# Softmax sums by adding transfers, and values two rounds behind the scores

## The edit

Values of a block are computed two rounds after its scores, ahead of the scores of the round. The probabilities (float32, `pf`) stay in buffers by group: two for the first, one each for the second and third. Once the first two groups are masked, a GpSimd queue adds the second group to the first by a transfer, then folds the upper 256 queries' columns of each head onto the lower ones, then adds the third group. The 512 columns that result are split into bf16 parts, and two sets of matmuls with ones, one for each part, give the sums, 64 rows for each head. Values go in two tiles of 64 rows. The copies between strips and their addition are gone. The splits of projections are put at places of the round by an estimated time, the attention has one round more, one raw weight buffer is gone, and the late weights are loaded in quarters.

```diff
-                        for strip in range(4):
+                        for h in range(2):
...
                             e.matmul(
-                                pv[32 * strip:32 * strip + 32, p0:p0 + m],
-                                vt[:, v0 + lhs:v0 + lhs + 32], probs[n % 2][:, c0:c0 + m],
+                                pv[64 * h:64 * h + 64, p0:p0 + m],
+                                vt[:, v0 + lhs:v0 + lhs + 64], probs[n % 2][:, c0:c0 + m],
...
-            for j, col in SUMMED:
+            e.wait_ge(s_zl, n + 1)
+            for sums in (zsh, zsl):
                 for h in range(2):
-                    for k, probs in enumerate((ph, pl)):
-                        strip = 64 * h + 32 * k
-                        c0 = FROM[j] + h * WIDE[j] + col
-                        ins = e.matmul(
-                            pv[strip:strip + 32, 256:512], ones[:, 0:32],
-                            probs[n % 2][:, c0:c0 + 256], start=False, stop=(j == 2),
-                            tile_position=(0, strip), skip_group_check=True)
+                    ins = e.matmul(
+                        pv[64 * h:64 * h + 64, 256:512], ones[:], sums[:, 256 * h:256 * h + 256],
+                        start=False, stop=(sums is zsl), tile_position=(0, 64 * h),
+                        skip_group_check=True)
...
-        for n in range(NB + 1):
+        for n in range(NB + 2):
+            if n >= 2:
+                weigh(n - 2)
             if n < NB:
                 scores(n)
-            if n >= 1:
-                weigh(n - 1)
...
# ScalarE, exponential(n, j)
-            if g >= 2:
-                e.wait_ge(s_p, g - 1)
+            if n >= 1 and j >= 1:
+                e.wait_ge(s_p, 3 * n - 2 + j)
+                e.wait_ge((s_za, s_zf)[j - 1], 16 * n)
+            if n >= 2 and j == 0:
+                e.wait_ge(s_zl, n - 1)
...
+        def block_sums_hi(n):
+            if n >= 1:
+                e.wait_ge(s_pv, n)
+            e.wait_ge(s_zf, 16 * (n + 1))
+            ident_act(by_head(zsh), part(pfa[n % 2], 0)).then_inc(s_zh, 1)
+
+        def inverse_sums(n):
             if n >= 1:
                 e.wait_ge(s_clo, n)
             e.wait_ge(s_pv, n + 1)
-            for strip in range(2):
-                to, of = 32 * strip, 32 * (strip ^ 1)
-                ident_act(cn[to:to + 32, :], pv[of:of + 32, 256:512]).then_inc(s_zx, 1)
...
+            e.activation(cn[:], pv[:, 256:512], AF.Ln, bias=0.0, scale=1.0).then_inc(s_rz, 1)
...
# VectorE
+        def block_sums_lo(n):
             if n >= 1:
-                e.wait_ge(s_clo, n)
-            e.wait_ge(s_pv, n + 1)
-            for strip in range(2, 4):
-                to, of = 32 * strip, 32 * (strip ^ 1)
-                e.tensor_copy(cn[to:to + 32, :], pv[of:of + 32, 256:512]).then_inc(s_zy, 1)
-
-        def add_sums(n):
-            e.wait_ge(s_zx, 2 * n + 2)
-            e.wait_ge(s_zy, 2 * n + 2)
-            e.tensor_tensor(cn[:], pv[:, 256:512], cn[:], op=ALU.add).then_inc(s_zs, 1)
+                e.wait_ge(s_pv, n)
+            e.wait_ge(s_zh, n + 1)
+            sub(by_head(zsl), part(pfa[n % 2], 0), by_head(zsh)).then_inc(s_zl, 1)
...
# GpSimd
+        def add_groups(n):
+            sums = part(pfa[n % 2], 0)
+            e.wait_ge(s_mask, 2 * n + 2)
+            e.wait_ge(s_p, 3 * n + 1)
+            e.dma_start(out=pfa[n % 2][:], in_=pfb[:], accum_op=ALU.add).then_inc(s_za, 16)
+            e.wait_ge(s_za, 16 * (n + 1))
+            e.dma_start(out=sums, in_=part(pfa[n % 2], 1), accum_op=ALU.add).then_inc(s_zb2, 16)
+            e.wait_ge(s_zb2, 16 * (n + 1))
+            e.wait_ge(s_exp, 3 * n + 3)
+            e.dma_start(out=sums, in_=by_head(pfc), accum_op=ALU.add).then_inc(s_zf, 16)
...
# SyncE
-                for dst, src in zip((wf_hi, wf_lo), wf_scr):
-                    e.dma_start(out=dst[:], in_=src).then_inc(s_wfin, 16)
+            if WF_IN <= n < WF_IN + 4:
                 e.wait_ge(s_pj, last_of(("K", NC - 1), ("Q", NC - 1)))
+                load_quarter(n - WF_IN, (wf_hi, wf_lo), wf_scr, s_wfin)
```

More of the change, by code:

```diff
@@ L25 @@
 LEAD = 2
-NRAW = 4
+NRAW = 3
 NEARLY_O, NEARLY_N, NEARLY_X = 5, 3, 2
@@ L32 @@
 WO_IN = NB - 10
+WF_IN = NB - 5
 NSLOT = NT + 3
@@ L47 @@
 )
-MASKED = ((128, 512, 0), (0, 128, 384))
+MASKED = ((128, 512, 0), (0, 128, 256))
 WIDE = (512, 512, 256)
 FROM = (0, 1024, 2048)
-SUMMED = ((0, 0), (0, 256), (1, 0), (1, 256), (2, 0))
 PADS = (0, 1, NP - 2, NP - 1)
@@ L83, in first_use @@
     kind, c, i = ev
-    last = NB - 10 + i + LEAD if c == NC - 1 else NB
+    last = NB - 9 + i + LEAD if c == NC - 1 else NB
     if kind == "K":
@@ L88, in first_use @@
         return min(last, 8 * c + 2 * i)
-    return 16 * c + max(0, (i - 4) // 2) + 1
+    return 16 * c + max(0, (i - 4) // 2) + 2
 def last_use(ev):
@@ L97, in last_use @@
         return 8 * c + 2 * i + 1
-    return 16 * c + 8 + min(7, i // 2) + 1
+    return 16 * c + 8 + min(7, i // 2) + 2
 def previous(ev):
@@ L145, in plan @@
 def plan():
-    chunks = spread() + [[]]
+    chunks = spread() + [[], []]
     made = {ev: k for k, r in enumerate(chunks) for ev in r}
-    weights = [[] for _ in range(NB + 1)]
-    load = [0.0] * (NB + 1)
+    weights = [[] for _ in range(NB + 2)]
+    load = [0.0] * (NB + 2)
     def put(ev, k, us):
@@ L185, with stations @@
 CHUNKS, WEIGHTS = plan()
+def stations():
+    at = [[[] for _ in PLACES] for _ in range(NB + 3)]
+    for n, r in enumerate(CHUNKS):
+        us = 3.6 if n >= 2 else 1.9
+        for ev in r:
+            us += PE_US.get(ev[0], 0.5)
+            k = next((k for k, p in enumerate(PLACES) if k and p >= us), None)
+            if ev is r[-1] and (k is None or len(r) > 2):
+                k = None
+            if k is None:
+                at[n + 1][0].append(ev)
+            else:
+                at[n][k].append(ev)
+    return at
+PLACES = (0.0, 5.6, 6.6, 7.4, 8.4, 9.0, 9.7, 10.4)
+SPLIT_AT = stations()
 PJ = {ev: n for n, ev in enumerate(FIRST + [ev for r in CHUNKS for ev in r])}
@@ L203 @@
 X_LATE = X_ORDER[4 + len(FIRST):]
[L204 to L208, removed]
+X_AT = [X_LATE[3 * n:3 * n + 3] for n in range(NB + 2)]
+O_AT = {NB - NEARLY_O + t + 1: t for t in range(NEARLY_O)}
+Q_AT = {NB - 2: 0, NB: 1}
+N_AT = {NB - NEARLY_O + t + 2: t for t in range(NEARLY_N)}
 def last_of(*kinds):
@@ L243, in build_nc @@
     mask_c = nc.inline_tensor(np.concatenate(
-        [ii >= jj, ii >= jj, ii <= jj, ii <= jj], axis=1).astype(np.float32), "mask_c").ap()
+        [ii >= jj, ii >= jj, ii <= jj], axis=1).astype(np.float32), "mask_c").ap()
     ceps_c = nc.inline_tensor(np.full((128, 1), 1e-5, np.float32), "ceps_c").ap()
@@ L271, in build_nc @@
     l2 = [enter(guards, f"l2_{i}", [128, 6]) for i in range(2)]
-    qs = [enter(guards, f"qs{i}", [128, 96]) for i in range(2)]
     stats = enter(guards, "stats", [128, 18])
@@ L276, in build_nc @@
     rope_sb = [enter(guards, f"rope{i}", [128, 256]) for i in range(2)]
-    mask = enter(guards, "mask", [128, 512])
+    mask = enter(guards, "mask", [128, 384])
     ones = enter(guards, "ones", [128, 64], BF16)
@@ L295, in build_nc @@
     END = VT + VR * 1024
-    TOP = END + 6144
+    PFC = END + 4096
+    ZS = PFC + 2048
+    TOP = ZS + 2048
     def at(place, name, shape, dt=F32):
@@ L310, in build_nc @@
     raw = [at(p, f"raw{i}", [128, D])
-           for i, p in enumerate((W + 12288, W + 16384, W + 20480, END))]
+           for i, p in enumerate((W + 12288, W + 16384, W + 20480))]
     wfr = at(W + 24576, "wfr", [128, 512])
@@ L317, in build_nc @@
              for k, s in enumerate(("hi", "lo"))] for j, n in enumerate(("k", "q"))] for i in range(2)]
-    pf = [at(PF + 4096 * i, f"pf{i}", [128, 1024]) for i in range(2)]
+    pfa = [at(p, f"pfa{i}", [128, 1024]) for i, p in enumerate((PF, END))]
+    pfb = at(PF + 4096, "pfb", [128, 1024])
+    pfc = at(PFC, "pfc", [128, 512])
+    zsh, zsl = [at(ZS + 1024 * i, f"zs_{s}", [128, 512], BF16) for i, s in enumerate(("hi", "lo"))]
     ph = [at(PP + 10240 * i, f"ph{i}", [128, 2560], BF16) for i in range(2)]
@@ L333, in build_nc @@
     bfb = at(VT + 24576, "bfb", [128, D])
-    junk = at(VT + 28672, "junk", [128, D], BF16)
-    xd = [at(p, f"xd{i}", [128, D]) for i, p in enumerate((END, PP + 10240))]
+    junk = at(W + 32768, "junk", [128, D], BF16)
+    xd = [at(QT + 4096 * i, f"xd{i}", [128, D]) for i in range(2)]
     tq, eq = [[at(p + q, f"{n}{i}", [128, D]) for i, p in enumerate((KQ + 8192, PF))]
@@ L339, in build_nc @@
     xtl = [at(PP + 4096 + 2048 * i, f"xtl{i}", [128, D], BF16) for i in range(2)]
+    qs = [at(VT + 30720 - 1024 + 512 * i, f"qs{i}", [128, 96]) for i in range(2)]
     ot = [at(KT + 4096 * i, f"ot{i}", [128, D]) for i in range(2)]
@@ L367, in ffn_bank, with pf_of, part, by_head @@
         return po[:, 0:256] if t == NT - 1 and a == 768 else pff[:, a:b]
+    def pf_of(n, j):
+        return pfa[n % 2] if j == 0 else (pfb, pfc)[j - 1]
+    def part(group, k):
```

(150 more changed lines are left out.)

13 lines of the change are left out of this document (3 added, 10 removed).

## The computation

```python
q = rope(x @ Wq.T + bq) / sqrt(64); k = rope(x @ Wk.T + bk); v = x @ Wv.T + bv   # 16 heads of 64
# chunks of 256 queries, each against 768 keys (one chunk before, its own, one after)
scores = einsum('bcxhd,bcyhd->bhcxy', qc, k3)
valid = (y >= xq) & (y <= xq + 2 * 256) & (kpos >= 0) & (kpos < s)
probs = softmax(where(valid, scores, -inf))
ctx = einsum('bhcxy,bcyhd->bcxhd', probs, v3)
x = layernorm(x + ctx @ Wo.T + bo)
x = layernorm(x + dequant(mx_quantize(x)) @ dequant(mx_quantize(weight)).T + bias)
```

## Baseline

| | |
|---|---|
| time, median of 3 runs | 1236.41 us (1235.4 to 1239.01) |
| profiled execution, its own time | 1230.88 us |
| its span, slowest core (all: 1224.4 to 1229.3) | 1229.3 us |
| TensorE matmul busy | 1206.4 us, 98% |
| VectorE busy | 872.7 us, 71% |
| ScalarE busy | 751.3 us, 61% |
| DMA, mean over the span | 84 GB/s |
| share of TensorE in the chain that ended last | 95% |

### Its profile

How to read it: one execution, slowest core, us unless ns; L and a number is a source line. 1 busy time by engine, 2 the same in 40 slices (tenths; PEclk the granted TensorE clock), 3 DMA queues, 4 the chain that set the end, 5 groups by cost and what they waited for, 6 DMA issues and landing times.

```text
span 1229.3 us, 34667 instructions; the slowest of 8 cores (1224.4 to 1229.3 us)
## 1 busy us (share of the span) xinstructions
PE 1206.4 (98%) x13616; PEld 753.4 (61%) x13616; DVE 872.7 (71%) x1397; ACT 751.3 (61%) x1194; POOL 31.7 (3%) x36
## 2 busy tenths in 40 slices
PE   6999999999999999999999999999999999999998
PEld 5767656777665677766567777755555444444444
DVE  5677778767878786778777777756578766656563
ACT  4476667766667676667767667766672545443443
POOL 0000000000000000000000000001001110101000
PEclk9999999999999999999999999999999999999999
DMA  9701303120122121203221011066756554633121
GB/s 272 238 9 28 88 23 87 28 61 15 45 83 79 35 63 28 66 19 92 62 66 38 18 32 37 10 186 175 222 130 146 138 130 112 153 98 75 52 49 72
DMA packets 76466, 103.27 MB, mean 84 GB/s; under 512 B 22416, under 2 KB 56336, under 8 KB 75792
## 3 DMA queue, kind: packets, MB, share of 16 engines
q1 hardware_dynamic: 71696, 84.27, 23.2%
q0 software_dynamic: 4608, 16.78, 7.1%
HBM read 59.08 MB, written 25.17 MB: 69 GB/s over the span
## 4 chain that ended last, share of the span: by engine, by line
PE 95%; issue 1%; DVE 1%; ACT 1%; DMA 1%; SPq 0%; ACTq 0%; DVEq 0%
PE pj L513 10%; PE pj L515 10%; PE pj L514 10%; PE pv L593 9%; PE sps L569 9%; PE pj L528 5%; PE pj L529 5%; PE pj L530 5%; PE po L624 5%; PE po L626 5%; PE po L625 5%; PE pff L670 4%; PE pff L671 4%; PE pff L672 4%; PE pv L604 3%
## 5 line engine op out<-in xcount | busy, mean ns | idle before, releaser
L892 DVE TENSOR_TENSOR pl<-pf,ph 128x1024 bf16<-128x1024 f32 (+1 forms) x192 | 200.8, 1046 | 54.7 <-ACT ph L717 52.5
L717 ACT ACTIVATE ph<-pf 128x1024 bf16<-128x1024 f32 (+1 forms) x192 | 175.5, 914 | 56.8 <-DVE pf L959 46.5
L789 ACT ACTIVATE pf<-sps,killb 128x512 f32<-128x512 f32 (+2 forms) x224 | 183.5, 866 | 35.9 <-PE sps L569 32.5
L528 PE MATMUL pj<-wv_hi,xs 128*128 128x256 bf16 x592 | 161.6, 273 | 4.5 <-DVE vt L892 3.7
L530 PE MATMUL pj<-wv_hi,xs 128*128 128x256 bf16 x592 | 161.4, 273 | 0.0
L529 PE MATMUL pj<-wv_lo,xs 128*128 128x256 bf16 x592 | 161.4, 273 | 0.0
L513 PE MATMUL pj<-xs,wk_hi 128*128 128x512 bf16 x312 | 118.4, 380 | 0.0
L514 PE MATMUL pj<-xs,wk_hi 128*128 128x512 bf16 x312 | 118.3, 379 | 0.0
L515 PE MATMUL pj<-xs,wk_lo 128*128 128x512 bf16 x312 | 118.3, 379 | 0.0
L569 PE MATMUL sps<-qt,kt 64*128 64x256 bf16 (+1 forms) x2304 | 116.4, 252 | 0.0
L593 PE MATMUL pv<-ph,vt 128*32 128x256 bf16 (+1 forms) x3072 | 110.1, 256 | 0.0
(11 more groups left out here) (145 smaller groups left out, 2074.6 us busy)
## 6 DMA issues: line engine op xcount, KB each, us to landing
xst<-xt SPq DMA_DIRECT2D x20, 512.0 KB, 10.8
xr<-xq SPq DMA_DIRECT2D x16, 512.0 KB, 4.3
xr<-bob POOLq DMA_DIRECT2D x16, 512.0 KB, 5.3
z<-bfb POOLq DMA_DIRECT2D x16, 512.0 KB, 6.7
out<-ot SPq DMA_DIRECT2D x15, 512.0 KB, 2.6
raw<-wk SPq DMA_DIRECT2D x8, 512.0 KB, 5.4
raw<-wvt SPq DMA_DIRECT2D x8, 512.0 KB, 7.0
raw<-wq SPq DMA_DIRECT2D x8, 512.0 KB, 5.7
```

The source lines that it names most:

```text
L528: e.matmul(bank[:, 0:256], x_hi, w_hi[:, w], start=(kc == 0), stop=False)
L717: return e.activation(dst, src, AF.Identity, bias=bias, scale=1.0)
L789: ins = e.activation(dst[:, :, p0:p0 + m], src[:, :, p0:p0 + m], AF.Exp, bias=killb[:, key:key + 1], scale=1.0)
L892: sub = lambda o, a, b: e.tensor_tensor(o, a, b, op=ALU.subtract)
```

## On the chip

Slower: a run takes 7.6% more time than it did.

The changed kernel takes 1330.74 us (median of 4 runs, 1327.19 to 1336.83) where the kernel before takes 1235.91 us beside it. The ratio is 1.076, with a 95% interval of 1.0735 to 1.0787: 95 us slower, where 1220 us, 16 us faster, had been forecast.

A forecast was written before the change was run, and what follows sets the result against it. The prediction took TensorE to bound the attention stage: 1236.4 us, less 21 for fewer sum matmuls, plus 2 for value matmuls in pairs, plus 3 for passed-on waits and the extra round, about 1220 us, range 1209 to 1236.

The forecast's parts named there:

- the saving: Sum matmuls over ones in 64 attention rounds: two sets in place of five, 0.11 us per set, about 21 us saved.
- the pairs: Value matmuls in attention, two side by side in place of four: may cost up to 6 us, taken as 2.
- the extra round: One more round at the end of attention: 3 us added for it together with ScalarE waits passed on through projection banks.
- the size of the chain, 14 us: Three adding transfers a block: 5.3 to 6.7 us for 512 KB, 4 us for each of 256 KB, so 14 us.
- a wait of 1 or 2 us there mostly stays off TensorE: Before the next round's third exponential: 1 or 2 us waiting for the third buffer, mostly harmless, probabilities being wanted two rounds later.
- waits of ScalarE passed on through the projection banks: ScalarE's waits in attention reaching TensorE through projection banks: 3 us added, together with the extra round.
- other loads: Other transfers under which the chain of adding transfers might take 18 us or more; named only in the slower case.
- The prediction's rival: Attention: chain 18 us or more, ScalarE stands, projection splits late, TensorE loses 0.4 us a round or more; 1245 us, chance 0.12.

## Looking back

### Why the prediction was wrong

The main cause of the measured outcome is the waiting for the three adding transfers of a block, which follow one another and take 16.6 us. ScalarE waits for the last of them before the third exponential of the next block. What it does behind that comes late, and TensorE then waits, before sums and before projections. With all three left out the kernel takes 1216 us in place of 1331; with the same traffic moved but not awaited, the time to the 56th of 64 blocks is 810 us, as against 806 without transfers and 876 in the change. So it is the latency and not the traffic.

**Held: the saving.** The prediction took three of five sets of sum matmuls at 0.11 us each in 64 rounds, 21 us. With those sets alone taken out of the kernel before, 21.5 us were gained (1232.2 to 1210.7).

**Held, and better than predicted: the pairs.** 2 us had been added for value matmuls in pairs of 64 rows. They cover 110.5 us in the kernel without transfers, and 110.1 us in strips before.

**Held: the extra round and the new order.** The extra round shared an allowance of 3 us. Without transfers the changed kernel has a span of 1210.6 us, the old one with equally few sums 1209.0 us. TensorE's busy times are 1184.9 and 1185.8 us.

**Failed, by a little: the size of the chain, 14 us.** The prediction took 5.3 to 6.7 us for the 512 KB transfer and 4 for each of 256 KB, all from issue to landing. The medians came out at 5.3, 4.3 and 3.8 us, 13.4 together. But each next issue comes 0.6 to 0.7 us after a landing, and some transfers are slower than their median: over the rounds in the middle in which ScalarE waits for the chain, the three steps take 5.9, 5.7 and 4.3 us on average, and 0.7 us passes before the first, which makes 16.6 us. That a small one costs most of what a large one does was foreseen. The Trainium skill ("DMA: Bandwidth & Descriptors", section "Anatomy of one DMA") gives a transfer from GpSimd a fixed part of about 2 us, mostly completion, besides bytes over 436 GB/s. That is an estimate of 3.2 us for 512 KB and 2.6 for 256 KB; the trace, with 5.3 and 3.8 to 4.3 for transfers that add, agrees in that half the size takes off only 1.0 to 1.5 us, but its times are 1.2 to 2.1 us above the estimate.

**Failed, and this decided it: "a wait of 1 or 2 us there mostly stays off TensorE".** The prediction asked whether the chain frees the third group's buffer before the third exponential of the next block, and took the two rounds between scores and values as slack. ScalarE did wait there, 146.9 us in 48 waits over the whole kernel, and it reached TensorE in two ways.

One is a loop. The sums of a block stand in TensorE's order before the scores of the block after next, and these scores lead to that block's own chain. Over all 46 blocks of the middle, those in which ScalarE did not wait included, the transfers took 16.2 us on average and the steps behind them (third exponential, splits, sums, scores, exponentials and mask) 10.1 us: 26.3 us for two rounds, when TensorE's own work is 26.2 us (13.08 us a round without transfers). So on average the two rounds held no slack at all, and a slow chain (up to 19.7 us) went over. The rounds took 14.25 us, 28.5 for two, and 70 us were lost up to block 56. TensorE waited for a block's sums 28.9 us up to there, as against 5.6 without transfers.

The other is the prediction's own term "waits of ScalarE passed on through the projection banks", which with the extra round had 3 us. A projection's bank is emptied by ScalarE and VectorE, which split it into hi and lo parts, and ScalarE does that behind its exponentials. Projections waited 23.9 us for such splits up to block 56, and not at all without transfers. (Of the 70 us, 48 are such idle time of TensorE; in the other 22 the same matmuls took longer, at the lower clock described below.)

What shows that the length of the chain decides is a threshold. With the 256 KB fold left out, a step of 5.7 us, which gives wrong sums, 64 of the 70 us were gone, and the kernel took 1237 us. With the scores put ahead of values and sums again, which cuts the loop through TensorE's order, only 27 us of the whole time came back (20 of them up to block 56), and the rest stayed with the third exponential's wait. So the loop over TensorE's order is a part of the loss and not all of it; how much of the rest is ScalarE's order, and how much the slow chains among the average ones, was not measured.

**Failed: the end of attention was not looked at.** The prediction spoke of "other loads" only in its rival. In the last eight rounds, where the two late weights, the context and the residual rows are loaded, the engines of the DMA are 82% in use. GpSimd hardly waits for VectorE there: it issues the first transfer of a block at 883.89, 902.39, 918.67 and 947.51 us, with a wait like this one for the fold to land:

```profile
901.67 1.21 POOL L1258 DMA_DIRECT2D pfa<-pfc  x1 [10.06 <-DMA pfa<-pfa]
```

The first three are 16 to 19 us apart. Here the chain's own pace is the limit, and 42 us were lost, of which TensorE waited 25.3 us for sums. In the same order stand the bias additions of the output projection. Four of them are issued between 937.3 and 945.0 us, and so the fourth of these chains comes 28.8 us after the third, though its lo part was ready at 935.9. For a residual row with its bias TensorE itself waited only 2.5 us in the change. How the 42 us split between the loads and those additions was not separated further; with nobody in the attention waiting for the chains, the eight rounds still lost 36 us, 30 of them before a late bias.

**The clock took its share.** Of the 115 us between the spans of the change and of the kernel without transfers, 81 are idle time of TensorE (106.6 less 25.7) and 34 are the same work taking longer (1219.0 less 1184.9 us busy), at a granted clock of 0.966 in place of 1.000. It goes with the idle time and not with the transfers: with all the transfers running and 18 us of idle time, the clock up to block 56 was 1.00; in the change, around two long waits of the last rounds, it was this (busy time by stretch; the clock is the third number from the end):

```profile
900.00:910.00 10.00, 0.73 (x14) 0.40 (x8) 2.35 (x4) 2.70 (x5) 3.25 (x3) 0.69 0.74 190
910.00:920.00 10.00, 10.00 (x88) 5.52 (x86) 4.17 (x5) 4.81 (x6) 2.14 (x3) 0.80 0.96 244
920.00:930.00 10.00, 2.42 (x32) 1.54 (x28) 2.35 (x4) 2.69 (x5) 0.43 (x2) 0.71 0.85 192
```

The prediction's rival was this mechanism: a chain of 18 us or more, ScalarE standing in order before its exponentials, and late splits of projections. It was given 0.4 us a round, 1245 us, and a chance of 0.12. It came true with a shorter chain, 16.6 us, and at 1.17 us a round in the middle; the late stretch and the clock were not in it.

### What to carry to other kernels

When work moves from a busy engine to transfers that others wait for, follow the dependences until they come back to the instruction that started them, divide the sum by the rounds it spans, and compare with the round of the bounding engine; free buffers and idle DMA engines say nothing of that. Count each step of such a chain with its landing and the gap after it, by averages and not by medians, and do it again for the stretch where other loads run. A loop that is only as long as the engine's own work is already too long, because its slow passes are lost: here it was 26.3 us against 26.2, and two rounds took 28.5. Look also at what else stands in order behind the engine that waits. The cheapest repair is to shorten the chain well under the limit: one 256 KB transfer less was worth 94 us here, in a kernel whose sums are then wrong.

### What the runs showed of the hardware

- Adding transfers within SBUF, 1 MB per 13 us, took the DMA engines' use from about 0.22 to 0.65 in the first 800 us and slowed TensorE, VectorE and ScalarE by nothing that can be seen: 792.3 us of TensorE busy in place of 789.3, VectorE 561.3 in place of 560.8.
- Within SBUF, an adding transfer of 256 KB lands 3.8 to 4.3 us after its issue, one of 512 KB 5.3 us after (medians).
- Three such in a row, each awaited, have a pace of their own of 16.2 us a block when the next chain waits for the last landing, and of 16 to 19 us in the late rounds of the change, with the DMA engines 82% in use.
- Value matmuls in two tiles of 64 columns cover the same time as in four of 32 (110.5 and 110.1 us), with half the instructions.
